# Expert stage of a recurrent block: the convolution's input rows scaled by ScalarE, norms behind expert 2, routing spread to expert 5, turns and projection one expert later

**Profile.** The page is one execution under the profiler, slowest core; times in us unless marked ns, Lnnn a source line. Parts: engine busy times, 40 slices in busy tenths (PEclk is TensorE's granted clock), DMA queues, the critical chain, the costliest instruction groups (busy, mean ns, idle before and its releaser), DMA issues. The chain is left out here.

```text
span 1845.1 us, 33311 instructions
## 1 busy us (share of the span) xinstructions
PE 1522.8 (83%) x10392; PEld 916.8 (50%) x10392; DVE 1463.3 (79%) x2711; ACT 1173.9 (64%) x1916; POOL 1093.5 (59%) x724
## 2 busy tenths in 40 slices
PE   4998899998888877888888888888888477787866
PEld 2444444444444434555555555555555266665652
DVE  4788888787888756888889888888889378788757
ACT  3556555555556537888788887888888355555534
POOL 3555555555555537878878787787878433333300
PEclk8999989999999996888788887888878698989978
DMA  4555555666555578555565555555555312121002
GB/s 133 158 172 155 171 155 169 177 186 194 181 154 164 153 227 170 137 138 145 139 152 137 136 146 141 149 137 143 144 143 132 111 50 68 45 60 54 2 1 91
DMA packets 275110, 245.50 MB, mean 133 GB/s; under 512 B 22832, under 2 KB 245040, under 8 KB 274992
## 3 DMA queue, kind: packets, MB, share of 16 engines
q1 hardware_dynamic: 274992, 244.05, 48.3%
HBM read 159.56 MB, written 84.41 MB: 132 GB/s over the span
## 5 line engine op out<-in xcount | busy, mean ns | idle before, releaser
L991 POOL TENSOR_TENSOR s_z<-s_a,s_dtb 128x1024 f32<-128x1024 f32 x256 | 596.3, 2364 | 8.4 <-DMA s_dtb<-dt 8.4
L1016 PE MATMUL s_U<-s_dtx,s_bd 32*128 32x256 f32 x2048 | 334.1, 449 | 103.5 <-DVE s_h L1182 71.4
L328 POOL TENSOR_TENSOR m_hid<-m_hb,m_cb 128x512 f32<-128x512 f32 x128 | 201.6, 1575 | 277.9 <-DVE m_hb L681 277.9
L1167 DVE TENSOR_TENSOR s_a<-s_h,s_dA 128x512 f32<-128x512 f32 x512 | 326.8, 679 | 34.0 <-ACT s_dA L1106 33.2
L1016 PEld LDWEIGHTS s_U<-s_dtx,s_bd 32*128 32x128 f32 x2048 | 198.9, 207 | 209.9 <-DVE s_h L1182 121.3
L1106 ACT ACTIVATE s_dA<-s_z 128x512 f32<-128x512 f32 x512 | 286.3, 592 | 11.9 <-DVE s_a L1167 6.1
L1182 DVE TENSOR_TENSOR s_h<-s_a,s_U 128x512 f32<-128x512 f32 x460 | 293.3, 677 | 0.0
L1098 ACT ACTIVATE s_z<-s_z 128x1024 f32<-128x1024 f32 x256 | 267.0, 1043 | 5.2 <-POOL s_z L991 5.2
L550 ACT ACTIVATE m_sl<-m_gu 128x512 f32<-128x512 f32 x144 | 85.7, 595 | 226.0 <-PE m_gu L386 225.7
L1060 PE MATMUL s_Y<-s_h,s_cd 128*32 128x256 f32 x2048 | 187.0, 529 | 0.2 <-DVE s_h L1182 0.2
L385 PE MATMUL m_gu<-m_xnT,m_gate_w 128*128 128x512 f32 x288 | 160.2, 640 | 0.0
(11 more groups left out here) (180 smaller groups left out, 2728.5 us busy)
## 6 DMA issues: line engine op xcount, KB each, us to landing
m_cb<-cs SPq DMA_DIRECT2D x64, 512.0 KB, 8.4
bcd<-m_bcd SPq DMA_DIRECT2D x32, 1024.0 KB, 12.0
s_dtb<-dt SPq DMA_DIRECT2D x256, 128.0 KB, 2.9
s_dtx<-dtx SPq DMA_DIRECT2D x128, 128.0 KB, 3.0
s_bd<-bcd SPq DMA_DIRECT2D x128, 128.0 KB, 3.1
s_cd<-bcd SPq DMA_DIRECT2D x256, 64.0 KB, 2.9
G<-m_G SPq DMA_DIRECT2D x16, 512.0 KB, 3.0
xc<-m_xc SPq DMA_DIRECT2D x16, 512.0 KB, 11.7
```

The costliest lines, as they stand in the source:

```text
L328: pool.tensor_tensor(hid[:, s], hb[:, s], cb[:, p, j], ALU.mult).then_inc(hid_ok.sem, 1)
L991: pool.tensor_tensor(z[:, t % ZR].rearrange("p (n d) -> p n d", n=4), a16[:], dtb[:, j % RING, t % 4].unsqueeze(1).broadcast_to([P, 4, DI] ...
L1016: mm = pe.matmul(U[:, t % 2, n // 2, n % 2 * DI:(n % 2 + 1) * DI], bd[r, s, q, n % 2 * P:(n % 2 + 1) * P], dtx[r, s, q], start=True, stop= ...
L1167: v.tensor_tensor(a[:, at], h[:, (t - 1) % HR, at], dA[:, at], ALU.mult).then_inc(v_ok.sem, 1)
```

**Old kernel.**

- time, median of three: 1850.32 us
- the profiled execution: its time, its span: 1846.92 us, 1845.1 us
- TensorE busy in the span: 83%
- VectorE busy: 79%
- ScalarE busy: 64%
- GpSimd busy: 59%
- granted clock of TensorE, mean of the span: 0.874

**Reference program.**

```python
xn = _layernorm(x)                                  # eps 1e-5
# mixer: a second norm of the same rows, projection, convolution over time
var  = jnp.mean(xn * xn, axis=-1, keepdims=True)
proj = (xn * rsqrt(var + 1e-06) * norm_w) @ W_in.T  # x_branch, gate
xc = silu(conv4(x_branch) + conv_b)
dt = soft_clamp(softplus(xc @ W_dt.T + b_dt), 0.001, 0.1, 0.5)
...                                                 # recurrence over 256 steps
# experts: 16 of width 64 and a shared one of width 128
scores = sigmoid(xn @ router_weight.T)              # groups, the best 4 of 16
routed = sum of combine[t, e] * (silu(xn @ gate[e].T) * (xn @ up[e].T)) @ down[e].T
g = silu(routed + shared)
x = x + s * g
```

**Change tried.** Per chunk, VectorE no longer writes `xr` (rows times the product of both norms' factors); ScalarE writes it from `xn`, scaled row by row by `rms`, after the tanh of expert 5 and before expert 6's silu. GpSimd's chain of small instructions loses its last link, starts one expert earlier, and the second power is written to `rms` at its end; the convolution's sums start one expert later. On VectorE the norms go from behind expert 5 to behind expert 2 and the routing's links, which were 5, 10, 10 and the rest behind experts 1 to 4, are 5, 4, 9, 5 and the rest behind experts 1 to 5. On TensorE `turn_c`, `turn_xr` and `project` come one expert later. The store of `xn` is issued earlier in the queue's order.

```diff
+        rms = sb("rms", [P, MQ])
...
-                link(pool.tensor_tensor(rstd[:, 0], pt[:, 0], mhalf[:], ALU.pow))
-                link(pool.tensor_tensor(pt[:, 1], rstd[:, 0], rstd[:, 0], ALU.mult))
+                link(pool.tensor_tensor(rstd[:], pt[:, 0], mhalf[:], ALU.pow))
+                link(pool.tensor_tensor(pt[:, 1], rstd[:], rstd[:], ALU.mult))
                 link(pool.tensor_tensor(pt[:, 2], pt[:, 1], mv[:, :, 1], ALU.mult))
                 link(pool.tensor_scalar(pt[:, 3], pt[:, 2], 1e-6, None, ALU.add))
-                link(pool.tensor_tensor(pt[:, 1], pt[:, 3], mhalf[:], ALU.pow))
-                link(pool.tensor_tensor(rstd[:, 1], pt[:, 1], rstd[:, 0], ALU.mult))
                 pool.sem_inc(rstd_ok.sem, 1)
+                ready(xr_ok, xr_ok.at(k, 0))
+                pool.tensor_tensor(rms[:], pt[:, 3], mhalf[:], ALU.pow).then_inc(rms_ok.sem, 1)
...
-                    if j == 1 and has_norms(kk):
+                    if j == 0 and has_norms(kk):
                         roots(k + 2)
...
-                    for c, t in (((0, 1),), ((0, 2),), ((0, 3),), ((1, 1),), ((1, 2),), ((1, 3),), (), ())[j]:
+                    for c, t in ((), ((0, 1),), ((0, 2),), ((0, 3),), ((1, 1),), ((1, 2),), ((1, 3),), ())[j]:
                         sum_taps(k1, c, t)
... TensorE
+                if has_experts(kk):
+                    gate_up(k, p, 6)
+                    down(k, p, 4)
                 if has_routing(kk):
                     pe.wait_ge(gr_ok.sem, gr_ok.at(k, 0))
                     turn_c(k1)
                 if has_experts(kk):
-                    gate_up(k, p, 6)
-                    down(k, p, 4)
+                    gate_up(k, p, 7)
+                    down(k, p, 5)
...
                     turn_xr(k2)
                 if has_experts(kk):
-                    gate_up(k, p, 7)
-                    down(k, p, 5)
+                    gate_up(k, p, 8)
+                    down(k, p, 6)
...
                     project(k2)
-                if has_experts(kk):
-                    gate_up(k, p, 8)
-                    down(k, p, 6)
                 if has_norms(kk):
                     turn_xn(k2)
... ScalarE
                     act.activation(abf, zf, ACT.Tanh, bias=b_tanh[:, 0:1], scale=A_DT).then_inc(a_dt.sem, 1)
+                if has_norms(kk):
+                    act.wait_ge(xn_ok.sem, xn_ok.at(k2))
+                    act.wait_ge(rms_ok.sem, rms_ok.at(k2))
+                    act.wait_ge(tp_r.sem, tp_r.at(k2, 0))
+                    for q in range(MQ):
+                        ins = act.activation(xr[:, q], xn[:, q], ACT.Copy, scale=rms[:, q:q + 1])
+                    ins.then_inc(xr_ok.sem, 1)
+                if has_experts(kk):
+                    main(k, p, 6)
                 if has_routing(kk):
...
                     act.activation(cT[:], one[0:E_ALL], ACT.Copy).then_inc(cT_ok.sem, 1)
-                if has_experts(kk):
-                    main(k, p, 6)
... VectorE
                 for q in range(MQ):
-                    v.tensor_scalar(xn[:, q], x_in[:, p, q], mv[:, q, 0:1], rstd[:, 0, q:q + 1],
-                                    ALU.subtract, ALU.mult)
-                    ins = v.tensor_scalar(xr[:, q], x_in[:, p, q], mv[:, q, 0:1], rstd[:, 1, q:q + 1],
+                    ins = v.tensor_scalar(xn[:, q], x_in[:, p, q], mv[:, q, 0:1], rstd[:, q:q + 1],
                                           ALU.subtract, ALU.mult)
...
-                    if j == 2 or j == 3:
-                        route(10)
+                    if j == 2:
+                        route(4)
+                        if has_norms(kk):
+                            norms_of(k + 2, p)
+                    if j == 3:
+                        route(9)
                     if j == 4:
-                        route(DCH + 1)
                         if has_experts(kk):
                             softplus(k)
-                    if j == 5 and has_norms(kk):
-                        norms_of(k + 2, p)
+                        route(5)
+                    if j == 5:
+                        route(DCH + 1)
```

More of the change, by code:

```diff
@@ L103, in expert_phase @@
         pt = sb("pt", [P, 4, MQ])
-        rstd = sb("rstd", [P, 2, MQ])
+        rstd = sb("rstd", [P, MQ])
+        rms = sb("rms", [P, MQ])
         xnT = sb("xnT", [P, 2, MT])
@@ L159, in expert_phase @@
         rstd_ok = cnt("rstd_ok", 1)
-        pchain = cnt("pchain", 7)
+        pchain = cnt("pchain", 5)
+        rms_ok = cnt("rms_ok", 1)
+        xr_ok = cnt("xr_ok", 1, 1)
         xn_ok = cnt("xn_ok", 1)
@@ L269, in body @@
                     store_diagonals(k - 1, 1)
+                if has_norms(kk):
+                    wait(xn_ok, xn_ok.at(k2))
+                    sp.dma_start(rows_of("xn", k2), xn[:]).then_inc(xn_st.sem, 16)
                 if has_routing(kk):
@@ L277, in body @@
                     sp.dma_start(scratch["cs"][bass.ds(k1 * E_ALL, E_ALL), :], cT[:]).then_inc(c_st.sem, 16)
-                if has_norms(kk):
-                    wait(xn_ok, xn_ok.at(k2))
-                    sp.dma_start(rows_of("xn", k2), xn[:]).then_inc(xn_st.sem, 16)
                 if has_routing(kk):
@@ L449, in turn_xr @@
             def turn_xr(k):
-                pe.wait_ge(xn_ok.sem, xn_ok.at(k))
+                pe.wait_ge(xr_ok.sem, xr_ok.at(k))
                 for q in range(MQ):
@@ L455, in turn_xn @@
             def turn_xn(k):
+                pe.wait_ge(xn_ok.sem, xn_ok.at(k))
                 for q in range(MQ):
@@ L544, in _ @@
             gr_ok.give(act)
+            xr_ok.give(act)
             def main(k, p, j):
@@ L698, in norms_of @@
                 v.wait_ge(tp_n.sem, tp_n.at(k, 0))
-                v.wait_ge(tp_r.sem, tp_r.at(k, 0))
+                v.wait_ge(xr_ok.sem, xr_ok.at(k, 0))
                 v.wait_ge(xn_st.sem, xn_st.at(k, 0))
                 for q in range(MQ):
-                    v.tensor_scalar(xn[:, q], x_in[:, p, q], mv[:, q, 0:1], rstd[:, 0, q:q + 1],
-                                    ALU.subtract, ALU.mult)
-                    ins = v.tensor_scalar(xr[:, q], x_in[:, p, q], mv[:, q, 0:1], rstd[:, 1, q:q + 1],
+                    ins = v.tensor_scalar(xn[:, q], x_in[:, p, q], mv[:, q, 0:1], rstd[:, q:q + 1],
                                           ALU.subtract, ALU.mult)
```

**After the run.** The kernel now needs 0.83% more time.

The changed kernel takes 1862.45 us (median of five, 1861.69 to 1867.44), the kernel before 1850.04 us (five, 1844.44 to 1851.58): ratio 1.0083, 95% interval 1.0063 to 1.0102. It is slower by 12.4 us. The profiled execution took 1861.97 us, its span is 1860.2 us.

The account below looks back on a forecast made before the run. Bound: VectorE up to the end of routing, then TensorE. Per chunk +3.9, -2.6 and -0.4 us give +0.9 us, 12 us over 13 or 14 chunks, taken as 7 us: 1857 us, between 1832 and 1872; slower 0.45.

Parts of the forecast that it names:

- The wait for the routing weights grows from 3.2 to about 4.5 us: TensorE at the turn of the routing weights: arrives 2.6 us later, yet waits about 4.5 us instead of 3.2.
- Routing ends 3.9 us later: VectorE, from expert 2's product: norms, softplus and expert 5's product add 3.3 us, one more delay beside GpSimd 0.6 us.
- TensorE gains 2.6 us by doing expert 6 first, and 0.4 us by the hidden wait on xrT: TensorE, per chunk: expert 6's matmuls already done at the turn, -2.6 us; wait on xrT hidden, -0.4 us.
- The clock stays low behind the wait as before: TensorE behind the wait: granted clock 0.51 for some 6 us; gate, up and down take 5.2 us instead of 2.6.
- the sum of a turn, +0.9 us: One chunk: +3.9 us until routing ends, -2.6 us for expert 6, -0.4 us for the wait on xrT.
- The chunk that the forecast was built on: One chunk of 512 rows: 41.0 us, TensorE busy for 37.35 of them and VectorE for 33.3.
- 12 us by the chunks, but I take 7 us: Whole kernel: 12 us over 13 or 14 chunks with all parts, cut to 7 us for waits counted twice.
- xr on ScalarE fits into its idle time: ScalarE: the xr rows moved from VectorE fit into its 18 us of idle time.
- The way to the other side: TensorE's clock holds: expert 7's matmuls 2.6 us, chunk saves 1.7 us, kernel 1828 us; faster by over 0.3%: 0.31.

**Why the prediction was right, and which of its terms were off.**

The main cause: the change puts 5.0 us more of VectorE's time ahead of the end of routing in each turn of the loop, and TensorE waits for that end. Routing ends 13.9 us after the start of expert 2's product before (339.67 to 353.58 us) and 18.9 us after (347.62 to 366.54 us). VectorE's rows of expert 2's product and of the last link of routing, before and then changed:

```profile
339.67 0.69 DVE L681 TENSOR_TENSOR m_hb<-m_sl,m_gu 128x512 f32<-128x512 f32 x1 [0.79 <-ACT m_sl L550]
352.55 1.03 DVE L801 SCALAR_TENSOR_TENSOR m_r_c<-m_r_tw,m_den 128x64 f32<-128x64 f32 x1
```

```profile
347.62 0.68 DVE L693 TENSOR_TENSOR m_hb<-m_sl,m_gu 128x512 f32<-128x512 f32 x1
366.32 0.22 DVE L811 SCALAR_TENSOR_TENSOR m_r_c<-m_r_tw,m_den 128x64 f32<-128x64 f32 x1
```

With VectorE's order of before put back alone (norms behind expert 5, the end of routing behind expert 4), the changed kernel took 1821.9 us instead of 1862.5 us. TensorE's new order was a gain: alone on the kernel before it took the time from 1846.6 to 1811.1 us. The change joins a gain of 35 us to losses of some 51 us; some 41 us of these are VectorE's order, and the other 10 us are not clear of the scatter of the times.

- "The wait for the routing weights grows from 3.2 to about 4.5 us." Right in direction, and confirmed; it is 5.07 us in the mean of 14 turns (71.0 us in all), against 3.16 us before (44.3 us). With TensorE's order of before put back in the changed kernel it was 7.95 us.
- "Routing ends 3.9 us later." The mis-sized term: it is 5.0 us. Its parts as written (1.05, 1.23 + 0.24 and 0.6 us) add up to 3.1 us and not to the 3.3 us used, a slip that brought it nearer. The norms cost 1.44 us instead of 1.05, as 0.32 us pass before the next product; softplus takes 1.14 us of the path instead of 1.47, and expert 5's product 0.6 us as read. The rest is delay beside GpSimd: eight of VectorE's instructions on this path take 0.7 to 1.1 us longer than alone, 8.0 us in all, against seven before with 6.1 us in all, so +1.9 us where I had put 0.6. For three of the eight an experiment shows that they wait for GpSimd: with four of GpSimd's sums cut to 8 columns, they fell from 1.19 to 0.17 or 0.22 us, and the kernel took 1841.8 us instead of 1862.5 us. For the other five it is argued from their times.
- "TensorE gains 2.6 us by doing expert 6 first, and 0.4 us by the hidden wait on xrT." Right: the wait on xrT is gone from the turns of the loop.
- "The clock stays low behind the wait as before." Half wrong. The clock fell, but up and down of expert 7 came back towards full speed. From the turn of the weights to the turn of xr TensorE took 4.5 to 5.0 us in two turns read, with expert 7's gate at 1.91 us in both, where turn, gate, up and down before took 6.0 us: 1.0 to 1.5 us regained.
- So the sum of a turn, +0.9 us, came out near the truth by luck, with two errors in it that cancel. To the end of routing it is +5.0 us instead of +3.9. From there to the next expert 2's product it is -4.1 and -4.6 us in two turns (27.2 us before, 23.0 and 22.5 us after) instead of -3.0, mostly because the clock came back sooner. These two turns grew by 0.9 and 0.4 us. The mean turn grew by 1.1 us, from 40.5 to 41.7 us, and the stage by 17.8 us.
- The chunk that the forecast was built on was not like all others: before the change TensorE also waited for VectorE's xr rows in nine of 14 turns, 12.3 us in all, and such a turn read closely took 40.4 us at a granted clock of 0.96, against 41.0 us at 0.92 in that chunk. The forecast had no term for these waits; they are gone in the changed kernel.
- "12 us by the chunks, but I take 7 us." The discount for waits counted twice had no row behind it. The measured 12.4 us lies at the undiscounted sum, but that is partly chance: in the traces the stage is 17.8 us longer and what follows it 2.7 us shorter, 15.1 us in all.
- "xr on ScalarE fits into its idle time." Right in the changed kernel: four rows in 1.26 us, and TensorE waits for xr only once, at the start. Not so in the changed kernel with VectorE's order of before: ScalarE then waits 2.4 us for the norms, and TensorE 2.45 us for ScalarE's copy behind them.
- The way to the other side, a clock that doesn't fall behind the wait, did not come about here: 0.66 granted over the 4.5 us behind it. It did where the wait was broken up: in the kernel before with TensorE's order alone the clock was 1.00 over the turn read, and no wait in it exceeded 1.32 us.

Beside it: of VectorE's two moves, spreading the end of routing behind softplus and expert 5 costs more. Put back alone it took the changed kernel to 1836.4 us; the norms put back alone, to 1854.0 us. These two runs and the one with GpSimd's narrow sums gave about half of what I had expected of them. In all three the next wait in line (expert 5's product, or ScalarE's silu) came forward, and in two the clock also took back part of what a shorter wait gave (5.6 and 5.9 us at 0.50 behind it).

**What to carry to other kernels.**

Where one engine waits for the end of another's chain, moving the waiting instruction later gains, and moving anything into the chain loses, though not one for one: the norms added 1.44 us to the chain, and taking them out again shortened it by 0.7 us. Read each half of such a change by itself, since here one half alone gave 35 us that the other gave away. Price an instruction that is moved among small ones by where it will meet GpSimd, not only by its own time. Don't discount a sum that was built per turn, unless a row shows the second counting, and read more than one turn before it is multiplied.

**What the runs showed of the hardware that I had not expected.**

Which of VectorE's small instructions were delayed beside GpSimd depended on their kind. GpSimd's timeline of the changed kernel, then VectorE's beside it:

```profile
316.35 2.19 POOL L331 TENSOR_TENSOR m_hid<-m_hb,m_cb 128x512 f32<-128x512 f32 x1 [2.44 <-DVE m_hb L693]
318.50 1.27 POOL L357 TENSOR_TENSOR m_acc<-m_tap 128x512 f32<-128x512 f32 x1
```

```profile
316.19 1.22 DVE L737 SCALAR_TENSOR_TENSOR m_z<-m_z,m_ab 128x1024 f32<-128x1024 f32 x1
317.33 1.30 DVE L797 TENSOR_TENSOR m_r_eq<-m_r_msk,m_top 128x64 f32<-128x64 f32 x1
318.66 0.22 DVE L798 TENSOR_REDUCE m_room<-m_r_gt 128x4 f32<-128x64 f32 x1
318.92 0.88 DVE L799 TENSOR_SCALAR m_room<-m_room 128x4 f32<-128x4 f32 x1
```

The eq link ends when GpSimd's product ends, and the tensor_scalar when GpSimd's sum ends (319.77 us), 0.88 us instead of 0.17; the reduce between them ran in 0.22 us while the same sum was under way. It goes the other way too: softplus started first, and GpSimd's product took 2.19 us instead of 1.27. The Trainium skill, SBUF — State Buffer, section "Who interferes with whom", says that tensor_tensor with both inputs in SBUF and tensor_scalar in its two-port modes contend with GpSimd, that tensor_reduce does not on trn2, and that the order of issue decides who waits. This trace agrees on the tensor_tensor (1.30 us), the reduce (0.22 us) and the order (2.19 us for GpSimd's product behind softplus). The tensor_scalar was delayed too (0.88 us), but no view shows the mode that it ran in.

The clock did not follow the length of the wait. Behind 5.09 us TensorE ran 4.5 us at 0.66; behind 3.49 us, 5.9 us at 0.50; behind two waits of 1.74 and 1.31 us with one short turn between them, 5.6 us at 0.50. Waits of 1.3 us and less, further apart, left it at 1.00, and so did waits of 1.20 and 2.45 us that began some 4 us apart, in the changed kernel with VectorE's order of before: behind the second, TensorE ran 7.3 us at 1.00 in the turn read.

Part of what the expert stage gained was missing later. From the stage's last matmuls to the end of the span the kernel before took 1162.8 us, the same with TensorE's new order alone 1166.1 us, and the changed kernel with VectorE's order of before 1176.0 us. The first 200 us of the scan, first in the kernel before and then in the last of these:

```profile
700.00:900.00 200.00, 175.79 (x1254) 105.63 (x1256) 172.49 (x296) 162.24 (x272) 166.44 (x78) 0.80 0.59 144
```

```profile
672.00:872.00 200.00, 176.54 (x1186) 106.16 (x1186) 164.90 (x283) 156.31 (x263) 158.15 (x74) 0.75 0.55 137
```

The same code ran at a granted clock of 0.80 and 0.75. Whether the busier stage ahead of it is the cause was not tried. The last kernel's four times also scatter more, from 1810.0 to 1831.8 us, and its profiled execution is the longest of them.
